# A new order of 662 steps, and 99 unread matmuls of constants between them

## Chip, cores and metric

The kernel runs on one core of a Trainium2 chip. The metric is the device time of one execution in microseconds (us); less is better. TensorE is called PE in the rows, VectorE DVE, ScalarE ACT, GpSimd POOL and SyncE SP.

## What is computed

The input `x` is 8 batches of 128 positions by 128 features; `ctx` has the same shape. Four layers follow each other. Each adds a gated attention block to `x` and then a gated feed-forward block:

```
x = x + tanh(g_xattn[l]) * xattn_l(layernorm(x), ctx)     # l = 0..3
x = x + tanh(g_ffn[l])   * ffn_l(layernorm(x))
```

- layer 0: a matrix-memory attention with exponential input and forget gates and 8 heads (stages `x0_*`), then a mixture of 8 experts, two per token, with a capacity (`f0_*`);
- layer 1: a linear layer on `x` and the mean of the context (`x1_*`), then a feed-forward block whose activations are rounded to 16 bits by a scale taken over the whole tensor, and whose weights are rounded to 4 bits (`f1_*`, weights by `w8_*`);
- layer 2: a masked self-attention (`a_*`) and a cross-attention (`b_*`) of 16 heads with a projection and three norms, then 8 experts (`f2_*`);
- layer 3: a cross-attention of 16 heads (`c_*`), then 8 small experts and a shared one (`f3_*`).

## The kernel before

All of it lives in SBUF; the weights come in by DMA in one fixed list that SP issues at the start. The work is cut into 662 steps, each a stage and an item (a batch 0 to 7, an expert with a half of the batches, or a half). A step is carried out by all engines that have work in it: PE makes products in PSUM, ACT and DVE read them, POOL does reciprocal roots of the norms and the low halves of split numbers.

The order of the steps is written out by hand in the table `PLACE` (lines 81 to 127): for each stage, the places of its items. `schedule()` sorts the steps by it, and each engine walks this one list and carries out its part of every step in turn. So an engine never overtakes within its own part: what stands behind a waiting instruction waits too. The places also fix PSUM: `Banks` hands out the eight banks in rotation, in the order of the steps. `banks.take` (line 184) makes PE wait until the reader of whoever had the bank eight units before is done.

Steps that the prediction speaks of:

- `x0_split`, `x0_stack`, `x0_score`, `x0_value`, `x0_back`, `x0_group`: one batch of attention 0. PE transposes stacks (lines 789, 797), multiplies a mask of constants and scores (805, 809, 707), values (707), transposes back (834); ACT copies and exponentiates between, DVE multiplies, normalises. The bank of `x0_back` is freed only by `x0_group`, on DVE (line 1507).
- `split0`, `split2`: for each expert, ACT rounds the up weights of layer 0 or 2 to f16 (line 1141) and POOL subtracts (line 643). `split_out`: the same of the down weights (lines 1147, 650).
- `w8`: PE transposes the rounded weights of `f1` (line 749), three blocks of three transposes.
- `router`: PE transposes an 8-row matrix (line 754); it waits for the DMA group that ends with it.
- `x1_z`, `x1_t`, `x1_out`, `f1_z`, `f1_t`: norms, transposes (line 720), products (lines 711, 901, 902) of layer 1.
- `f1_scale`, `f1_up`, `f1_gate`, `f1_prod`, `f1_out`, `f1_down`: a maximum over all, then products (line 707), rounding chains on DVE, ACT and POOL, and the product down (line 926).
- `f2_route`, `f3_route`, `f3_gt`, `f3_gate`, `f3_down`: routing logits (line 707), transposed gates (861), gates spread over the rows (707), products down (1065 to 1070).

Of the kernel before, what the change touches and what calls it, by code (L numbers as in the profile page):

```python
# [78 lines left out]


PLACE = {
# [19 lines left out]
    "a_stack": [265, 268, 273, 284, 287, 299, 314, 319], "a_max": [269, 278, 280, 289, 296, 310, 318, 331],  # L101
    "a_again": [277, 282, 292, 301, 312, 321, 326, 345], "a_exp": [279, 288, 295, 308, 316, 330, 338, 350],
    "a_av": [285, 294, 304, 315, 323, 340, 352, 359], "b_kv": [286, 298, 306, 325, 328, 343, 355, 371],
    "a_back": [290, 305, 309, 327, 336, 349, 362, 372], "a_wt": [297, 311, 324, 335, 344, 356, 366, 377],
    "a_wo": [302, 317, 329, 339, 348, 364, 374, 382], "a_norm": [307, 322, 333, 342, 351, 368, 376, 389],
    "b_qt": [313, 332, 346, 357, 363, 380, 390, 402], "b_q": [320, 337, 354, 360, 378, 387, 394, 405],
    "b_stack": [334, 347, 361, 379, 386, 396, 403, 415], "b_max": [341, 353, 367, 385, 393, 400, 408, 423],
    "b_again": [358, 369, 381, 392, 406, 412, 424, 445], "b_exp": [365, 373, 391, 399, 417, 422, 433, 450],
    "b_av": [370, 384, 395, 410, 426, 428, 440, 454], "b_back": [375, 397, 398, 414, 429, 431, 446, 459],
    "b_wt": [383, 401, 407, 421, 438, 444, 453, 470], "b_wo": [388, 404, 411, 425, 442, 452, 461, 474],  # L110
    "b_norm": [409, 413, 419, 434, 451, 468, 475, 481], "b_ft": [416, 420, 432, 436, 456, 472, 479, 488],
    "b_f": [418, 430, 435, 441, 464, 476, 483, 492], "b_last": [427, 439, 443, 449, 469, 485, 491, 497],
# [7 lines left out]
    "c_stack": [541, 544, 554, 568, 590, 598, 602, 615], "c_max": [546, 556, 559, 575, 594, 604, 612, 619],  # L120
    "c_again": [555, 560, 564, 584, 603, 611, 621, 627], "c_exp": [558, 562, 573, 593, 610, 618, 624, 631],
    "c_av": [565, 569, 578, 600, 616, 623, 632, 635], "c_back": [571, 581, 591, 606, 625, 628, 636, 640],
    "c_wt": [580, 589, 597, 614, 629, 638, 642, 645], "c_wo": [585, 592, 601, 617, 633, 641, 644, 647],
    "f3_z": [599, 607, 609, 620, 637, 649, 651, 652], "f3_t": [608, 613, 622, 626, 646, 650, 653, 654],
    "f3_route": [630, 655], "f3_up": [634, 656], "f3_gt": [639, 658], "f3_gate": [643, 659], "f3_down": [648, 660],
    "f3_back": [657, 661],
}


# [29 lines left out]
def psum_units(stage, item):  # L159

    if stage == "x0_gate":
        return ["gates"] if item == 0 else []
    return UNITS.get(stage, [])


class Banks:
# [79 lines left out]
def gated_stack(nc, t):  # L246
    order = schedule()
    with ExitStack() as ctx:
# [21 lines left out]
        identb = sb("identb", [P, P], BF16)  # L270
        ones = sb("ones", [P, P])
        tri = sb("tri", [P, P])
        maskT = sb("maskT", [P, 4, P], BF16)
# [44 lines left out]
        w1 = late[:, 0:2 * D]  # L318
# [13 lines left out]
        router = sb("router", [NE, D])  # L332
# [115 lines left out]
        banks = Banks(order, psum, full, free)  # L448
# [253 lines left out]
        def _(pe):  # L702
# [3 lines left out]
            def one(out, a, b_):  # L706
                return mm_(out, a, b_, start=True, stop=True)  # L707
# [12 lines left out]
                banks.fill(tr(u[:, 0:P], z[:, b, :], ident[:, :]), key, b, "u")  # L720

            for stage, b in order:
                if stage == "setup":
                    pe.wait_ge(sem("ident_ready"), 1)
                    loaded(pe, "x")
                    for i in range(2):
                        u = banks.take(pe, "setup", 0, f"ctx{i}")
# [4 lines left out]
                    u = banks.take(pe, "setup", 0, "gate_w")  # L732
# [3 lines left out]
                elif stage == "w1":  # L736
                    loaded(pe, "l1")
                    u = banks.take(pe, stage, b, "u")
# [4 lines left out]
                    u = banks.take(pe, stage, b, "bq")  # L743
                    banks.fill(one(u[0:2, 0:D], b1c[:, :], wB[:, 0, :]), stage, b, "bq")
                elif stage == "w8":
                    pe.wait_ge(sem("w8_ready"), b + 1)
                    u = banks.take(pe, stage, b, "u")
# [3 lines left out]
                elif stage == "router":  # L751
                    loaded(pe, "l1")
                    u = banks.take(pe, stage, b, "u")
# [15 lines left out]
                elif stage == "x0_forget":  # L769
                    pe.wait_ge(sem("const_ready"), 1)  # L770
                    pe.wait_ge(sem("log_forget"), 1)
                    u = banks.take(pe, stage, 0, "csum")
# [7 lines left out]
                elif stage == "x0_stack":  # L780
# [12 lines left out]
                    for i, st in enumerate((ast, mst)):  # L793
                        for j in range(4):
                            h = b * H0 + 2 * j
# [979 lines left out]
```

## Time and profile before

| | us |
|---|---|
| median of 3 runs | 508.0 (506.18 to 508.94) |
| the profiled execution | 510.06 |
| its span, first to last instruction | 508.1 |
| mean granted TensorE clock, as a share of full speed | 0.892 |

PE is busy for 398.8 us of the span, DVE for 389.2, ACT for 318.5, POOL for 258.7.

The span is what the rows describe. The 2 us between it and the profiled execution's time lie before the first and after the last instruction. "PEclk" in the rows is the clock that TensorE was granted, 1.00 being 2.4 GHz and 0.50 being 1.2 GHz.

### The profile page before, as it was taken

The page shows a single profiled execution, that of the slowest core. Times are in us where ns is not written, and L with a number is a line of the kernel's source. Part 1 is how long each engine was busy: PE and PEld are TensorE (multiplying, and loading weights), DVE is VectorE, ACT ScalarE, POOL GpSimd, SP SyncE. Part 2 cuts the span into 40 slices and gives each one's busy share as a digit, 9 for nine tenths or more (in the row PEclk, how much of TensorE's full clock was granted, in tenths as well). Part 3 has the DMA queues.
Part 4 walks back from the last instruction along what each step waited for, and adds up shares of the span by engine and source line. Part 5 has one row for each costly group of instructions (what it writes and reads, how often), then busy time and mean ns, then how long its engine had stood idle before and what let it go on. Part 6 is the DMA issues. An engine that isn't in the chain of part 4 may idle for free.

```text
span 508.1 us, 11365 instructions
## 1 busy us (share of the span) xinstructions
PE 398.8 (78%) x4113; PEld 257.6 (51%) x4113; DVE 389.2 (77%) x1061; ACT 318.5 (63%) x664; POOL 258.7 (51%) x415
## 2 busy tenths in 40 slices
PE   1637577899999769003999999888978999899986
PEld 1624343456666533002656667665555666666432
DVE  5556876998798776677976888988998869887742
ACT  1249767655555137733699989865547567989550
POOL 2554778865476573760944641154764775231200
PEclk9999955599999658655999999987999999999998
DMA  6950000290000000000000000000000000000001
GB/s 203 227 43 4 3 0 2 63 255 2 2 1 1 1 0 1 0 1 0 1 3 3 1 4 3 1 3 1 1 1 1 2 1 2 3 2 3 2 5 37
DMA packets 26002, 11.28 MB, mean 22 GB/s; under 512 B 16358, under 2 KB 22876, under 8 KB 25948
## 3 DMA queue, kind: packets, MB, share of 16 engines
q1 hardware_dynamic: 25948, 10.56, 8.5%
q8 instruction: 34, 0.56, 0.4%
q14 instruction: 20, 0.16, 0.1%
HBM read 10.03 MB, written 0.52 MB: 21 GB/s over the span
## 4 chain that ended last, share of the span: by engine, by line
PE 42%; DVE 30%; ACT 11%; POOL 8%; issue 6%; DMA 1%; SPq 1%; DVEq 0%; ACTq 0%
PE psum L707 12%; PE psum L889 5%; DVE qs L1693 4%; PE psum L876 2%; PE psum L874 2%; PE psum L875 2%; ACT phase L1268 2%; POOL work L656 2%; DVE at L1597 2%; DVE work L1585 2%; PE psum L1070 2%; DVE z L1315 2%; POOL rstd L562 2%; DVE stats L1307 2%; PE psum L714 2%
## 5 line engine op out<-in xcount | busy, mean ns | idle before, releaser
L656 POOL TENSOR_TENSOR work<-work 128x512 f16<-128x512 f32 x64 | 73.7, 1174 | 41.8 <-ACT work L1156 41.8
L560 POOL TENSOR_SCALAR vr<-mv 128x1 f32<-128x1 f32 x88 | 19.7, 224 | 93.2 <-DVE mv L1309 92.3
L1095 ACT ACTIVATE phase<-psum 128x1024 f16<-128x1024 f16 (+2 forms) x60 | 50.8, 862 | 22.1 <-PE psum L707 10.6
L1693 DVE TENSOR_REDUCE qs<-psum 128x4 f16<-128x512 f32 x96 | 59.6, 688 | 4.4 <-PE psum L980 3.8
L1156 ACT ACTIVATE work<-work 128x512 f16<-128x512 f32 x64 | 37.8, 628 | 29.7 <-DVE work L1585 25.4
L889 PE MATMUL psum<-wout,work 128*128 128x128 f16 x768 | 48.9, 222 | 8.8 <-POOL work L656 7.1
L562 POOL TENSOR_TENSOR rstd<-vr,mhalf 128x1 f32<-128x1 f32 x88 | 50.2, 571 | 7.3
L889 PEld LDWEIGHTS psum<-wout,work 128*128 128x128 f16 x768 | 45.4, 99 | 15.0 <-POOL work L656 9.3
L874 PE MATMUL psum<-zTh,split 128*128 128x512 f16 x128 | 51.2, 400 | 0.9 <-DVE work L1585 0.8
L1268 ACT ACTIVATE phase<-psum 128x512 f32<-128x512 f32 x96 | 49.7, 614 | 2.7 <-PE psum L707 2.2
L875 PE MATMUL psum<-zTl,split 128*128 128x512 f16 x128 | 51.2, 400 | 0.0
L876 PE MATMUL psum<-zTh,split 128*128 128x512 f16 x128 | 51.1, 399 | 0.0
L1209 ACT ACTIVATE work<-psum 128x512 f32<-128x512 f32 x64 | 37.0, 593 | 22.3 <-PE psum L876 20.4
L1585 DVE TENSOR_TENSOR work<-work,psum 128x512 f32<-128x512 f32 x64 | 41.6, 679 | 6.8 <-ACT work L1209 5.6
L1597 DVE SCALAR_TENSOR_TENSOR at<-psum,gate,at 128x128 f32<-128x128 f32 x112 | 31.2, 340 | 6.8 <-PE psum L889 6.8
L1095 ACT ACTIVATE zT<-psum 128x128 f32<-128x128 f32 x64 | 17.5, 282 | 28.2 <-PE psum L720 27.8
L1315 DVE TENSOR_SCALAR z<-x,mv,rstd 128x128 f32<-128x128 f32 x64 | 25.2, 402 | 12.9 <-POOL rstd L562 12.6
L720 PE MATMUL psum<-ident,z 128*128 128x128 f32 x64 | 20.7, 354 | 11.9 <-DVE z L1315 9.5
L643 POOL TENSOR_TENSOR split<-stage_f,split 128x512 f16<-128x512 f32 x16 | 18.9, 1186 | 20.6 <-ACT split L1141 20.6
L707 PE MATMUL psum<-phase,late 128*32 128x128 f32 x768 | 27.7, 288 | 0.3
L637 POOL TENSOR_SCALAR_AFFINE_SELECT phase<-phase 128x512 f32<-128x512 f32 x32 | 19.2, 628 | 11.1 <-ACT phase L1268 11.1
L909 PE MATMUL psum<-ident,mx 128*1 128x128 f32 (+1 forms) x4 | 1.4, 359 | 29.3 <-DVE mx L1653 18.1
(336 smaller groups left out, 987.1 us busy)
## 6 DMA issues: line engine op xcount, KB each, us to landing
stage_f<-in_L_ffn_W_in SPq DMA_DIRECT2D x1, 2048.0 KB, 11.4
stage_f<-in_L_ffn_w SPq DMA_DIRECT2D x1, 2048.0 KB, 8.4
x<-in_x SPq DMA_DIRECT2D x1, 512.0 KB, 4.2
c<-in_ctx SPq DMA_DIRECT2D x1, 512.0 KB, 5.4
w<-in_L_ffn_W SPq DMA_DIRECT2D x2, 256.0 KB
out<-x SPq DMA_DIRECT2D x8, 64.0 KB, 1.6
phase<-in_L_ffn_w_up SPq DMA_DIRECT2D x1, 192.0 KB
phase<-in_L_ffn_w_gate SPq DMA_DIRECT2D x1, 192.0 KB
```

The costliest lines, as they stand in the source:

```text
L562: ch.do(pool.tensor_tensor(rstd[:, col:col + 1], vr[:, col:col + 1], mhalf[:, 0:1], ALU.pow), sem("rstd_ready"))
L656: ch.do(pool.tensor_tensor(hidl[:, n % 2, k, :], act[:, n % 2, k, :], hidh[:, n % 2, k, :], ALU.subtract), sem("hid_low"))
L707: return mm_(out, a, b_, start=True, stop=True)
L874: mm_(u, winh[stage[:2]][:, e, f:f + P], xh, start=True, stop=False)
L875: mm_(u, winh[stage[:2]][:, e, f:f + P], xl, start=False, stop=False)
L876: last = mm_(u, winl[stage[:2]][:, e, f:f + P], xh, start=False, stop=True)
L889: last = mm_(u[:, j * D:(j + 1) * D], h_[:, n % 2, k, j * P:(j + 1) * P], wout16[:, w_, e, k, :], start=(k == 0 and i == 0), stop=(k == 1 ...
L1095: ch.do(A(out, view(u), ACT.Copy), banks.freed(stage, b, name))
L1268: ch.do(A(pT[:, n % 2, j, :, :], u, ACT.Exp, scale=scale), banks.freed(stage, b, f"t{j}"))
L1585: ch.do(tt(act[:, n % 2, k, :], act[:, n % 2, k, :], u, ALU.mult), free_of(stage, b, f"g{k}"))
L1597: ch.do(stt(acc[:, bb, :], ps, s, acc[:, bb, :], ALU.mult, ALU.add), fr)
L1693: ch.do(v.tensor_reduce(groups(qs[:, b, :, 3 * DA:3 * DA + 1], 4)[:, j], u, AX.X, ALU.max, negate=True), free_of(stage, b, f"s{j}"))
```

## The change

The table `PLACE` is replaced: 584 of the 662 steps get another place, by 4 places in the mean, 31 of them by more than 10. The step list and the work in each step stay. A second table `WARM` names 54 steps; ahead of each of them PE issues one to six matmuls, 99 in all, each of `identb` (128x128 bf16, constant) with `maskT` (128x512 bf16, constant) into the first bank of the step that follows. The step's own first matmul overwrites the bank, so nobody reads these products. They wait for that bank, ahead of the waits for the step's data.

```diff
 PLACE = {
...
-    "x0_split": [27, 35, 39, 42, 46, 50, 59, 65], "x0_forget": [34], "x0_stack": [36, 37, 43, 48, 52, 61, 69, 78],
-    "x0_score": [38, 40, 47, 53, 58, 67, 75, 87], "x0_value": [41, 45, 54, 55, 66, 79, 83, 91],
-    "x0_back": [44, 51, 57, 62, 74, 82, 86, 94], "x0_group": [49, 56, 60, 71, 77, 92, 93, 96], "router": [63],
-    "split0": [64, 76, 88, 89, 99, 100, 102, 104], "f0_z": [68, 70, 72, 80, 84, 97, 98, 101],
-    "f0_t": [73, 81, 85, 90, 95, 106, 107, 108], "w1": [103],
...
-    "w8_back": [138, 148, 191], "w8": [147, 158, 226], "x1_norm": [149, 157, 167, 171, 186, 187, 189, 199],
...
-    "f1_t": [185, 202, 205, 212, 216, 217, 218, 224], "split_out": [207, 220, 225, 228, 229, 235, 247, 252],
-    "split2": [221, 222, 223, 231, 233, 243, 248, 447], "f1_scale": [227], "f1_up": [230, 232, 234, 236, 237, 238],
-    "f1_gate": [239], "f1_prod": [240], "scale_rows": [241], "f1_out": [242],
-    "f1_down": [244, 245, 246, 251, 254, 255, 261, 263], "x2_z": [249, 250, 253, 260, 264, 270, 271, 281],
...
+    "x0_split": [28, 30, 39, 43, 47, 55, 62, 68], "x0_forget": [35], "router": [36],
+    "x0_stack": [37, 38, 44, 50, 59, 64, 72, 79], "x0_score": [40, 41, 46, 56, 63, 70, 78, 88],
+    "x0_value": [42, 48, 51, 61, 69, 76, 84, 89], "x0_back": [45, 52, 60, 67, 73, 82, 86, 91],
+    "x0_group": [49, 57, 66, 71, 81, 90, 92, 95], "split0": [53, 74, 87, 97, 98, 99, 102, 104],
+    "f0_z": [54, 65, 75, 77, 83, 93, 96, 103], "f0_t": [58, 80, 85, 94, 100, 101, 107, 108], "w1": [105],
...
+    "split_out": [184, 201, 222, 233, 234, 235, 244, 258], "f1_t": [191, 210, 211, 215, 217, 221, 226, 227],
+    "split2": [200, 213, 218, 219, 228, 231, 236, 271], "w8": [214, 223, 230], "scale_rows": [220],
+    "f1_scale": [229], "f1_up": [232, 237, 238, 239, 240, 241], "f1_gate": [242], "f1_prod": [243], "f1_out": [245],
+    "f1_down": [246, 247, 249, 250, 254, 257, 261, 267], "x2_z": [248, 251, 252, 255, 263, 264, 272, 276],
...
 }
...
+WARM = {
+    ("x0_stack", 0): 1, ("x0_stack", 5): 5, ("x0_stack", 6): 2, ("x0_score", 0): 1, ("x0_score", 1): 1,
+    ("x0_score", 2): 1, ("x0_score", 3): 2, ("x0_score", 4): 1, ("x0_score", 5): 2, ("x0_score", 6): 1,
+    ("x0_score", 7): 1, ("x0_back", 0): 1, ("x0_back", 4): 1, ("x0_back", 5): 1, ("f0_t", 0): 2, ("f0_t", 1): 2,
+    ("f0_t", 3): 2, ("f0_t", 7): 1, ("f0_count", 0): 1, ("w8", 2): 6, ("x1_t", 3): 1, ("x1_t", 4): 4,
+    ("x1_t", 5): 2, ("x1_t", 6): 1, ("x1_t", 7): 2, ("x1_out", 1): 3, ("x1_out", 2): 2, ("f1_t", 0): 2,
+    ("f1_t", 5): 1, ("f1_t", 6): 1, ("f1_t", 7): 4, ("f1_gate", 0): 5, ("f1_prod", 0): 1, ("f1_out", 0): 4,
+    ("a_max", 3): 1, ("a_wt", 0): 1, ("a_kv", 6): 1, ("a_wo", 5): 1, ("b_kv", 7): 1, ("b_stack", 7): 1,
+    ("b_again", 5): 2, ("b_again", 7): 5, ("b_exp", 6): 1, ("b_av", 5): 1, ("b_f", 3): 2, ("f2_route", 0): 1,
+    ("f2_t", 4): 2, ("c_max", 1): 1, ("c_exp", 1): 2, ("c_wo", 2): 1, ("c_wo", 6): 1, ("f3_route", 1): 2,
+    ("f3_gt", 1): 1, ("f3_gate", 1): 3,
+}
...
             for stage, b in order:
+
+                for _ in range(WARM.get((stage, b), 0)):
+                    u = banks.take(pe, stage, b, psum_units(stage, b)[0])
+                    one(u, identb[:, :], maskT[:, :, :].rearrange("p h q -> p (h q)"))
```

## Rows read from the trace of the kernel before

**Rows 1.** The page: granted clock in 40 slices, in tenths of full speed.

```profile
PEclk9999955599999658655999999987999999999998
```

**Rows 2.** The page: shares of the chain that ended last, by engine.

```profile
PE 42%; DVE 30%; ACT 11%; POOL 8%; issue 6%; DMA 1%; SPq 1%; DVEq 0%; ACTq 0%
```

**Rows 3.** Busy time by stretch: length, busy by engine, clock, DMA share, GB/s.

```profile
38.00:63.00 25.00, 17.42 (x276) 10.91 (x274) 18.12 (x59) 21.28 (x48) 14.87 (x25) 1.00 0.01 4
63.00:101.00 38.00, 29.41 (x169) 15.43 (x170) 29.57 (x78) 26.31 (x58) 31.37 (x43) 0.56 0.06 15
...
162.00:189.00 27.00, 17.63 (x103) 12.78 (x102) 20.91 (x71) 8.20 (x25) 16.86 (x32) 0.64 0.00 1
...
206.00:241.00 35.00, 4.65 (x19) 3.90 (x20) 26.52 (x39) 17.97 (x19) 17.62 (x11) 0.52 0.00 0
241.00:333.00 92.00, 87.66 (x1346) 61.12 (x1349) 75.81 (x209) 78.90 (x182) 42.48 (x86) 0.98 0.01 2
...
480.00:508.00 28.00, 21.14 (x59) 8.87 (x57) 10.54 (x39) 8.40 (x14) 1.60 (x4) 0.87 0.07 19
```

**Rows 4.** PE alone by single microseconds: length, busy, clock, DMA, GB/s.

```profile
64.00:65.00 1.00, 0.00 (x0) 0.50 0.00 0
...
480.00:481.00 1.00, 1.00 (x3) 0.71 0.00 0
```

**Rows 5.** PE's instructions in order, attention 0; in brackets the idle time before.

```profile
45.85 0.60 PE L805 MATMUL psum<-maskT,identb 128*128 128x512 bf16 x2 [0.85 <-ACT phase L1095]
...
65.51 0.61 PE L797 MATMUL psum<-ident,work 128*128 128x128 f16 x4 [3.30 <-DVE t L1507]
...
67.67 1.03 PE L805 MATMUL psum<-maskT,identb 128*128 128x512 bf16 x2 [0.48 <-ACT phase L1095]
```

**Rows 6.** The chain that ended last, 63 to 101 us: start, length, piece.

```profile
65.51 1.05 PE psum L797 x8
...
100.70 0.58 PE psum L707
```

**Rows 7.** Instructions of PE in order, 162 to 202 us.

```profile
162.50 1.50 PE L889 MATMUL psum<-wout,work 128*128 128x128 f16 x24
166.12 2.53 PE L889 MATMUL psum<-wout,work 128*128 128x128 f16 x24 [2.12 <-POOL work L656]
...
176.58 0.28 PE L711 MATMUL psum<-bias,minus 2*128 2x128 f16 x1
...
178.16 0.28 PE L711 MATMUL psum<-bias,minus 2*128 2x128 f16 x1
...
189.29 12.74 PE L707 MATMUL psum<-phase,w8T 128*128 128x512 f32 x24 [3.29 <-DVE phase L1621]
```

**Rows 8.** The chain that ended last, 240 to 247 us.

```profile
240.23 0.53 ACT split L1141
...
240.83 1.16 POOL split L643
...
245.30 1.11 POOL split L643
```

**Rows 9.** PE's instructions: routing and wide products at either clock.

```profile
347.80 1.72 PE L707 MATMUL psum<-routerT,zT 128*128 128x8 f32 x8
...
465.74 0.76 PE L707 MATMUL psum<-wg,zT 128*128 128x8 f32 x6
...
469.08 3.60 PE L707 MATMUL psum<-zT,w 128*128 128x512 f32 x8
```

**Rows 10.** PE's 512-column matmuls that follow each other, at full clock.

```profile
159.33 0.38 PE L875 MATMUL psum<-zTl,split 128*128 128x512 f16 x1
159.54 0.38 PE L876 MATMUL psum<-zTh,split 128*128 128x512 f16 x1
```

**Rows 11.** SP's issue of `router`, and the DMA share (second last column) afterwards.

```profile
22.33 0.34 SPq L542 DMA_DIRECT2D router<-in_L_ffn_router_w  x1
...
26.00:27.00 1.00, 1.00 0.13 7
```

More of the change, by code:

```diff
@@ L81 @@
 PLACE = {
[19 rows of a table removed]
[L101 to L110, printed above, removed]
@@ L111 @@
-    "b_norm": [409, 413, 419, 434, 451, 468, 475, 481], "b_ft": [416, 420, 432, 436, 456, 472, 479, 488],
-    "b_f": [418, 430, 435, 441, 464, 476, 483, 492], "b_last": [427, 439, 443, 449, 469, 485, 491, 497],
[7 rows of a table removed]
-    "c_stack": [541, 544, 554, 568, 590, 598, 602, 615], "c_max": [546, 556, 559, 575, 594, 604, 612, 619],
-    "c_again": [555, 560, 564, 584, 603, 611, 621, 627], "c_exp": [558, 562, 573, 593, 610, 618, 624, 631],
-    "c_av": [565, 569, 578, 600, 616, 623, 632, 635], "c_back": [571, 581, 591, 606, 625, 628, 636, 640],
@@ L123 @@
[L123 to L126, printed above, removed]
[19 rows of a table added]
+    "a_stack": [266, 273, 277, 283, 287, 295, 312, 319], "a_max": [275, 284, 286, 296, 299, 308, 317, 328],
+    "a_again": [281, 289, 293, 300, 307, 318, 331, 337], "a_exp": [285, 292, 298, 305, 314, 326, 339, 348],
@@ new lines @@
+    "a_av": [290, 297, 303, 316, 322, 341, 349, 355], "b_kv": [291, 301, 309, 323, 332, 351, 356, 366],
+    "a_back": [294, 304, 313, 327, 338, 354, 358, 368], "a_wt": [302, 310, 330, 335, 342, 360, 369, 382],
+    "a_wo": [306, 320, 333, 340, 353, 367, 379, 388], "a_norm": [315, 325, 343, 346, 363, 378, 383, 394],
+    "b_qt": [321, 329, 344, 359, 370, 380, 387, 398], "b_q": [324, 334, 352, 364, 375, 385, 391, 409],
+    "b_stack": [336, 347, 357, 371, 389, 397, 400, 425], "b_max": [345, 350, 361, 374, 395, 402, 407, 428],
@@ new lines @@
+    "b_again": [362, 365, 373, 399, 412, 420, 421, 446], "b_exp": [372, 377, 393, 404, 415, 426, 430, 452],
+    "b_av": [376, 384, 403, 408, 429, 432, 450, 459], "b_back": [381, 392, 406, 417, 434, 438, 455, 466],
+    "b_wt": [386, 396, 410, 424, 437, 448, 463, 472], "b_wo": [390, 405, 416, 427, 442, 453, 469, 475],
+    "b_norm": [401, 414, 422, 433, 449, 461, 478, 480], "b_ft": [411, 419, 436, 441, 456, 467, 484, 490],
+    "b_f": [413, 423, 439, 443, 462, 476, 487, 498], "b_last": [418, 435, 444, 445, 470, 489, 491, 502],
[7 rows of a table added]
@@ new lines @@
+    "c_stack": [541, 548, 561, 570, 583, 595, 601, 610], "c_max": [543, 552, 568, 574, 589, 600, 607, 616],
+    "c_again": [551, 562, 575, 585, 598, 609, 617, 627], "c_exp": [556, 565, 581, 591, 605, 611, 621, 633],
+    "c_av": [567, 572, 588, 597, 614, 619, 629, 637], "c_back": [573, 579, 593, 613, 620, 624, 634, 642],
+    "c_wt": [586, 599, 604, 618, 628, 631, 639, 646], "c_wo": [592, 603, 608, 623, 630, 635, 644, 648],
+    "f3_z": [594, 612, 622, 626, 640, 641, 649, 652], "f3_t": [606, 615, 625, 632, 645, 650, 653, 654],
@@ L127 @@
+    "f3_route": [636, 655], "f3_up": [638, 657], "f3_gt": [643, 658], "f3_gate": [647, 659], "f3_down": [651, 660],
+    "f3_back": [656, 661],
 }
```

33 rows, old and new, of the table PLACE are left out of this document.

## The prediction

> **What bounds the kernel now.** I read the chain that ended last first, by engine. TensorE holds 42% of it and VectorE 30%, ScalarE and GpSimd the rest [rows 2]. So no engine is the bound throughout, and a change has to be priced stretch by stretch. Then the granted clock in slices [rows 1]: it falls to 0.5 or near it in slices 6 to 8 and 14 to 19, and dips later. The mean of 0.892 over 508.1 us means 508.1 x 0.108 x 2 = 110 us at 1.2 GHz. Third, the stretches [rows 3], where the reader should ask of each slow stretch whether TensorE's work there is on the chain. From 206 to 241 us it is not: the clock is 0.52, but TensorE works only 4.65 of 35 us, waiting for the rounding chains. So about 34 of the 110 us are worth nearly nothing. From 63 to 101 us (0.56) and from 162 to 189 us (0.64) TensorE works 29.4 of 38 and 17.6 of 27 us, handing batches round with the other engines. There a slow matmul is partly on the path. From 241 to 333 us TensorE works 87.7 of 92 us at 0.98; there is no clock to win and little room for extra matmuls.
>
> What goes before a fall is seen in single instructions. TensorE waits 3.30 us for VectorE ahead of the matmul at 65.51 [rows 5], and the clock is 0.50 at 64 us [rows 4]. That wait is one of order: the second bank of `x0_stack` 6 (place 69) is that of `x0_back` 3, which `x0_group` 3 frees two places later, at 71. A 2.12 us wait stands at 166.12 [rows 7]. But a fall also comes at 480 us with TensorE busy the whole microsecond [rows 4], on transposes and products with few rows just before. Keeping TensorE busy is therefore not the same as keeping its clock.
>
> **The cost of one unread matmul.** It has the form of line 805's (the same operands). Two 512-column matmuls in a row start 0.21 us apart at full clock [rows 10], and twice that, 0.43, at half; the pair of line 805 takes 0.60 and 1.03 us at the two clocks [rows 5]. 99 of them are 99 x 0.21 = 20.8 us of TensorE at full clock. Where they fill idle time they cost nothing; behind the bank wait and ahead of data that has arrived, each costs its 0.21 to 0.43. The bounds of this unknown are 0 and 20.8 us (some 30 with the first two stretches at half clock).
>
> **Attention 0, 38 to 101 us (29 unread matmuls).** Nine pieces of TensorE on the chain in the slow part sum to 7.05 us, of which the first and last are shown [rows 6]. Line 805 took 0.60 warm and 1.03 cold [rows 5], a ratio of 0.58, so a held clock gives 7.05 x 0.42 = 3.0 us. The rest of the chain there is on engines whose clock does not change. The new order puts `x0_stack` 6's banks behind work that is long done, so the 3.30 us wait goes. I count 1.0 of it, with 0 and 3.3 as bounds, since VectorE is busy 29.6 of 38 us and is late next. Two waits of the same kind stand in the new table: `f0_t` 1 (place 80) needs the bank that `x0_group` 4 (81) frees, with two unread matmuls behind it, and `x0_value` 7 (89) that of `x0_group` 5 (90). Before there were three such places, so this is no clear win. The cost: 29 x 0.21 = 6.1 us into 63 - 46.8 = 16.2 us of idle time [rows 3]; I take a quarter as exposed, 1.5 us. Net -2.5. `router`, moved from place 63 to 36, makes TensorE wait for a DMA group much earlier, ahead of the whole attention. SP issues its last transfer at 22.33 and the DMA engines have fallen to 0.13 of their time at 26 us [rows 11], while the waits of `x0_forget` keep TensorE beyond that: cost 0. If the transfer were late, everything would stand behind it.
>
> **Layer 1 up to its products, 162 to 202 us (23 unread matmuls and 6 before `w8` 2).** The last `f0_down` took 2.53 us where the one before took 1.50 [rows 7]: -1.0. In `x1_out` two batches start 1.58 us apart at half clock (the rows of line 711 [rows 7]); at full clock this would be about 0.92, but VectorE, busy 20.9 of 27 us [rows 3], then sets the pace. I take 0.2 us a batch for five batches, -1.0, with 0 and -3.3 (5 x 0.66) as bounds. `split2` 0 and `split_out` 0 and 1 now stand at places 200, 184 and 201, in POOL's queue ahead of norm roots that VectorE waits for. At 1.16 us for a `split2` [rows 8] that is +0.7 (0 to 1.9). `f1_up` ran 24 passes in 12.74 us; eight such passes at full clock take 3.60 us [rows 9], so 24 take 10.8: -1.9. The six matmuls before `w8` 2, and that step itself, lie in the 3.29 us in which TensorE waits for VectorE [rows 7], 6 x 0.43 = 2.6 us even at half clock: cost 0. Of the other 23, `f1_t` 7's four stand right ahead of a maximum over all batches; I take a sixth of 23 x 0.21 = 4.8 as exposed, +0.8. Net -2.4.
>
> **Rounding chains and `f1_down`, 206 to 250 us (10 unread matmuls).** They run just after `f1_up`, `f1_prod` and a small product, while the next steps wait for others: 0, and no gain either. The order does more. The chain shows a rounding on ScalarE and two subtractions on GpSimd, 0.53 + 1.16 + 1.11 us, between `f1_down` and the norm roots queued behind them [rows 8]: `split2` 5 and 6, at places 243 and 248. In the new table they stand at 231 and 236, and `split2` 7 at 271, so none is left there. That is 2.8 us; `f1_down` at half clock then paces, and I take -2.3 (0 to -2.8).
>
> **Layers 2 and 3.** Eight routing products take 1.72 us cold [rows 9], and 8/6 x 0.76 = 1.0 warm: -0.7, with `f2_route` and `f2_t` 4 carrying three unread matmuls. From 480 to 508 us the clock is 0.87 [rows 3], so 28 x 0.13 x 2 = 7.3 us run at half and cost at most 3.6. Only the second half of layer 3 has unread matmuls in its gaps (6), and the first fall came without a gap [rows 4], so -1.0 (0 to -3.6). The 22 in attentions `a`, `b`, `c` go where TensorE is nearly full: 22 x 0.21 = 4.6, half of it exposed, +2.3. All else that is reordered I set to 0, with 3 us either way.
>
> **Sum.** -2.5 - 2.4 - 2.3 - 0.7 - 1.0 + 2.3 = -6.6 us (gains 11.2, exposed matmuls 4.6). Against the profiled execution's 510.06 (span 508.1) that is 503.5; against the median of the runs, 508.0, it is 501.4.
>
> The Trainium skill says in "TensorE: Matmul & The Clock Gate", Part 4, that transposes do not count as a busy TensorE in the way matmuls do. The fall at 480 us with TensorE busy [rows 4] agrees. By that rule a stretch mostly of transposes can lose its clock in spite of the filled gaps, which is the first rival below; without that fall's stretch the sum would be -5.6.
>
> **Rivals.** *The clock is held in half the places.* The clock's terms are 3.0 + 1.0 + 1.0 + 1.9 + 0.7 + 1.0 = 8.6; with half of them, 508.0 - 2.3 = 505.7. For it: one or two matmuls (0.2 to 0.4 us) against waits of 1 to 3 us, and the fall without a wait. *The clock falls as before.* Then the order gives 1.0 + 2.3 - 0.7 = 2.6, and the unread matmuls cost 2 x (1.5 + 0.8) + 2.3 = 6.9: 512.3, slower. It decides the sign once less than a quarter of the clock's terms comes. *The queue.* A matmul that waits for its bank holds everything behind it; the 3.30 us wait [rows 5] shows how an occupied bank stalls all later work. If all 99 came onto the path, 508.0 - 11.2 + 20.8 = 517.6; the sign turns at 11.2 / 0.21 = 53 of the 99. Against it: most of the 54 banks were freed five places or more before.
>
> The same page's Part 3, "What overlaps and what doesn't", has matmuls in strict order, none overtaking; the wait in [rows 5] agrees, and by it this rival is possible.
>
> *All of the gain, nothing exposed.* 508.0 - 11.2 = 496.8, or 494.5 with all of the 3.3 us wait. For it: TensorE idles 16 us in attention 0 alone.
>
> **Chances and range.** The forecast (499 to 504.5) 0.45, half the clock 0.20, no clock 0.10, the queue 0.07, the full gain 0.18. The range that leaves out no more than 2 in 10 is 494.5 to 509. A difference below 0.5%, 2.5 us, can't be told from none here. Faster by more: 0.45 + 0.18 and a fifth of the half-clock case, 0.67; within: 0.16; slower: 0.17.
>
> **What would show it.** In the profile after: the clock near 1.00 from 63 to 101 and from 162 to 189 us; no wait of 3 us before `x0_stack` 6; `f1_up` in 10.8 to 11.5 us; no line 643 between `f1_down` and its roots; the lowest clock still between the rounding steps; idle time before the unread matmuls' successors, not moved to after them. I would be wrong if the falls come at other places, or if VectorE, next in line, takes the whole gain in attention 0 and layer 1. Also if the reordered attentions, which I set to 0, gain or lose several microseconds of their own.

## Result: 20 us faster, three times the forecast

| | before | after |
|---|---|---|
| median, us | 508.0 (506.2 to 509.3, 10 runs) | 487.8 (486.8 to 489.8, 9 runs) |
| the profiled execution / its span, us | 510.06 / 508.1 | 488.45 / 486.3 |
| mean granted clock | 0.892 | 0.942 |

The ratio is 0.9608, with a 95% interval of 0.9589 to 0.9628: 19.9 us less. The forecast was 6.6 us less, 501.4, and its range of 494.5 to 509 does not hold the result. The direction was right; the size was not, and neither was where it comes from. All ratios here leave out executions over 1.5% above the fastest of the same kernel (three of the ten of e2 below, two of the twelve of e9, one of the twelve of e11), which the medians do hold.

First the page of the changed kernel: the clock in slices, the chain by engine, and the unread matmuls as a group (count, busy us, mean ns, idle before).

```profile
PEclk9999997799999999555999999899999999999999
PE 47%; DVE 25%; ACT 11%; POOL 8%; issue 6%; DMA 1%; SPq 1%; DVEq 0%; ACTq 0%
L721 PE MATMUL psum<-maskT,identb 128*128 128x512 bf16 x99 | 31.5, 396 | 1.4 <-DVE t L1525 1.4
```

Against [rows 1] the fives of slices 6 to 8 and the six of slice 14 are gone; the three fives left are the rounding chains. The time at 1.2 GHz is 486.3 x 0.058 x 2 = 56 us, where it was 110. TensorE's share of the chain rose from 42% to 47% and VectorE's fell from 30% to 25% [rows 2]. If a better clock were all of it, TensorE's share would have fallen. That is the first sign that something else happened.

The same stretches as in [rows 3], shifted to the same work (length, busy by engine, clock):

```profile
38.00:63.00 25.00, 20.35 (x295) 12.46 (x295) 20.55 (x62) 21.36 (x48) 18.02 (x31) 1.00 0.01 2
63.00:93.50 30.50, 20.00 (x169) 10.75 (x167) 26.40 (x72) 24.78 (x55) 28.60 (x39) 0.87 0.05 13
152.00:177.60 25.60, 20.67 (x145) 12.98 (x143) 22.95 (x81) 10.08 (x28) 20.16 (x36) 1.00 0.00 1
194.00:228.00 34.00, 7.30 (x26) 5.15 (x27) 26.58 (x41) 15.69 (x16) 14.71 (x6) 0.51 0.00 0
228.00:320.00 92.00, 87.97 (x1313) 60.54 (x1315) 73.56 (x207) 77.32 (x179) 41.96 (x87) 0.98 0.01 2
460.50:486.30 25.80, 20.14 (x63) 8.69 (x62) 9.46 (x35) 8.34 (x13) 0.78 (x2) 0.91 0.07 21
```

And TensorE's instructions at the places that the prediction named: the stack of batch 6, the last `f0_down`, `f1_up`, the first routing of layer 2, and the products down of layer 3, first and second half.

```profile
65.74 0.39 PE L815 MATMUL psum<-ident,work 128*128 128x128 f16 x4
...
156.62 1.51 PE L907 MATMUL psum<-wout,work 128*128 128x128 f16 x24
...
177.67 10.54 PE L721 MATMUL psum<-phase,w8T 128*128 128x512 f32 x24 [0.78 <-ACT w8T L1113]
...
333.98 0.95 PE L721 MATMUL psum<-routerT,zT 128*128 128x8 f32 x8
...
460.51 5.40 PE L1088 MATMUL psum<-split,w 128*128 128x512 f32 x8
...
477.15 3.70 PE L1088 MATMUL psum<-split,w 128*128 128x512 f32 x8
```

The 3.30 us wait of [rows 5] is gone; `f0_down` takes 1.51 for 2.53 with no 2.12 us before it [rows 7]; `f1_up` 10.54 for 12.74; the routing 0.95 for 1.72 [rows 9]. All this was forecast. The first half of layer 3 is still cold.

**Where the time went.** The run is cut at eight instructions that all kernels have. Each column is the time of one profiled execution; "order alone" and "matmuls alone" are experiments e13 and e2 below.

| stretch, us | before | order alone | matmuls alone | after |
|---|---|---|---|---|
| start to `f0_count` | 100.7 | 95.4 | 100.1 | 93.5 |
| to `f1_up` | 88.6 | 84.0 | 88.0 | 84.2 |
| to the maximum behind it | 14.4 | 13.9 | 14.6 | 12.2 |
| to `f1_down` (roundings) | 34.6 | 34.6 | 34.6 | 34.6 |
| to the first `a_max` | 11.2 | 12.8 | 11.2 | 12.2 |
| to `f2_route` 0 | 98.3 | 95.3 | 100.5 | 97.3 |
| to `f2_route` 1 | 39.2 | 34.7 | 38.5 | 34.5 |
| to `f3_route` 0 | 78.7 | 80.3 | 80.3 | 80.7 |
| to the end | 42.4 | 38.9 | 42.4 | 37.2 |

The new order has most of it. Against it the matmuls gain 1.9 us at the start and 1.7 at `f1_up`, and take 2.0 back in attentions `a` and `b`. The 1.7 at the end is not theirs: e1 below, the same kernel as e13, takes 37.1 us there without any of them. The e13 column also flatters the order: this execution took 491.9 us at a clock of 0.916, while the median of the six is 494.9 and four of them had a clock of 0.899 to 0.904. So by ratios the matmuls are worth more than the 3.5 us that the two columns differ by.

### The profile page after: what moved, and what is told of

Same layout as the page of the kernel before. It is cut to its first block, busy times and chain, and to the rows that moved or that the text cites. A ratio compares the mean times of both kernels' runs of the same rounds, so it can differ in the third digit from the quotient of the medians.

```text
span 486.3 us, 11566 instructions
## 1 busy us (share of the span) xinstructions
PE 399.9 (82%) x4212; PEld 257.0 (53%) x4212; DVE 379.7 (78%) x1061; ACT 318.6 (66%) x664; POOL 259.9 (53%) x415
## 4 chain that ended last, share of the span: by engine, by line
PE 47%; DVE 25%; ACT 11%; POOL 8%; issue 6%; DMA 1%; SPq 1%; DVEq 0%; ACTq 0%
PE psum L721 13%; PE psum L907 6%; PE psum L892 3%; PE psum L893 3%; PE psum L894 3%; POOL work L670 3%; ACT phase L1113 2%; PE psum L998 2%; ACT phase L1286 2%; POOL rstd L576 2%; PE psum L728 2%; PE psum L984 2%; DVE qs L1711 2%; PE psum L1088 2%; DVE work L1603 2%
## 5 line engine op out<-in xcount | busy, mean ns | idle before, releaser
L892 PE MATMUL psum<-zTh,split 128*128 128x512 f16 x128 | 49.6, 387 | 0.2 <-POOL zTl L675 0.2
L893 PE MATMUL psum<-zTl,split 128*128 128x512 f16 x128 | 49.4, 386 | 0.0
L894 PE MATMUL psum<-zTh,split 128*128 128x512 f16 x128 | 49.3, 385 | 0.0
L721 PE MATMUL psum<-maskT,identb 128*128 128x512 bf16 x99 | 31.5, 396 | 1.4 <-DVE t L1525 1.4
L734 PE MATMUL psum<-ident,z 128*128 128x128 f32 x64 | 19.1, 317 | 9.9 <-DVE z L1333 8.7
L721 PE MATMUL psum<-phase,late 128*32 128x128 f32 x768 | 26.6, 277 | 0.2
```

What stands on the lines that cost most here:

```text
L892: mm_(u, winh[stage[:2]][:, e, f:f + P], xh, start=True, stop=False)
L893: mm_(u, winh[stage[:2]][:, e, f:f + P], xl, start=False, stop=False)
L894: last = mm_(u, winl[stage[:2]][:, e, f:f + P], xh, start=False, stop=True)
```

## Experiments

Each of the sixteen ran beside the kernel before on the same chip. A ratio is to those runs, and microseconds behind it are 508.0 times its distance from 1.

### The two halves of the change (e1, e2, e13)

**e1_order_only**, new places, no unread matmul:

```diff
-WARM = { ("x0_stack", 0): 1, ("x0_stack", 5): 5,
...
+WARM = {}
```

> The new table of places, none of the 99 unread matmuls. Theory 1 (the clock is the cause: without the matmuls TensorE idles and falls to half speed as before, so the order by itself brings little): 502 to 508 us, clock 0.88 to 0.91. Theory 2 (the order is the cause, the matmuls are filler): 486 to 491 us.

Measured: 492.5 us, ratio 0.9713 (0.9677 to 0.9750).

**e2_warm_only**, the old `PLACE` with the 99 matmuls:

> The old table of places with the 99 unread matmuls ahead of the same steps. Theory 1 (clock): 493 to 500 us, clock 0.92 or more, the three parts 63 to 101, 162 to 202 and 480 to 508 us shorter. Theory 2 (order): 505 to 512 us, the matmuls costing what they take. If both parts work and add up, this and the order-only kernel together lose 20 us against before.

Measured: 511.7 us (507.5 to 517.3), ratio 1.0045 (1.0014 to 1.0075).

**e13_order_again**, the first once more, with more runs:

> The new table of places without any unread matmul, once more and in more runs: it is the base of the two runs after it. Theory (the first such run, ratio 0.971): 0.971 of before, -14.6 us. Rival (the sum of the four parts alone): -10.7 us, 0.979.

Measured: 494.9 us, ratio 0.9722 (0.9685 to 0.9758).

So the order alone brings some 14 us of the 20. The matmuls alone cost 2.3 us, with 0.7 to 3.8 as the interval. On the new order they are worth 5 to 6 (0.9608 against 0.9713 and 0.9722). The clock rows of e1, then of e2:

```profile
PEclk9999965889999769555999999999999999999989
```

```profile
PEclk9999887799999979555999999999999999899997
```

e1's clock is 0.915, 83 us at 1.2 GHz; e2's is 0.926, 510.2 x 0.074 x 2 = 76 us. By the ratios the kernel with the better clock is 17 us slower. In e2 the granted clock from 63 to 100 us is 0.77 where it was 0.56 [rows 3], and `f0_count` comes 0.6 us earlier. So on the old order a faster TensorE in attention 0 brings next to nothing, net of the matmuls that make it faster; the two were not separated.

### Does the unread work matter, and is there too little of it? (e3, e4, e12)

**e3_narrow** makes each unread matmul 8 columns wide instead of 512. The waits for banks and the instruction count stay.

```diff
-                    one(u, identb[:, :], maskT[:, :, :].rearrange("p h q -> p (h q)"))
+                    one(u[:, 0:8], identb[:, :], maskT[:, 0, 0:8])
```

> The changed kernel with each unread matmul 8 columns wide instead of 512, same place and same bank wait. If what counts is TensorE's activity, this is as the order-only kernel within 2 us and the clock as there. If it is anything else about the extra instructions (their waits for banks, the order in which banks are taken), it stays at 486 to 491 us.

Measured: 495.5 us, ratio 0.9764 (0.9707 to 0.9821), clock 0.915, `f1_up` in 12.24 us.

```profile
183.19 12.24 PE L721 MATMUL psum<-phase,w8T 128*128 128x512 f32 x24 [0.84 <-DVE phase L1639]
```

The gain of the matmuls is gone, and nothing is won over the order alone; the median is even 2 us worse, inside the intervals. So their gain is not a by-product of the added waits or of finer pacing.

**e4_more** adds 27 in the gaps that stayed cold (`f0_count` had 1 before):

```diff
+    ("f0_count", 0): 16, ("f1_down", 0): 6, ("f0_t", 4): 3, ("f3_gate", 0): 3,
```

> The changed kernel with 26 more: 16 instead of 1 ahead of f0_count (4.27 us idle there, then 5 us at half clock), 6 ahead of f1_down 0 (2.62 us idle, then 4.1 us at half clock), 3 ahead of f0_t 4, 3 ahead of f3_gate 0 (3.2 us at half clock in its products). Clock theory: 482 to 485.5 us (-2.2, -1.3 and up to -1.6). If the extra ones come to stand on the path instead: 488 to 492.

Measured: 486.5 us, ratio 0.9586 (0.9541 to 0.9631), clock 0.946: not to be told from the change itself.

**e12_lean** is e4 without the 32 of attentions `a`, `b`, `c` and of the rounding chains:

> The changed kernel with the unread matmuls where they looked useful: those of attentions a, b, c (22) and of the rounding chains (10) left out, and those of the run before that had more of them kept (16 ahead of f0_count, 6 ahead of the first f1_down, 3 ahead of f0_t 4 and of f3_gate 0); 94 in all. Theory: the 22 are exposed at half their time and the 10 do nothing, so -2 us against the run with more (486.5), 484.5. Rival: they hold a clock that is near its limit in a, b and c too, and without them a fall comes at a new place: +1 to +4 us, 488 to 490.

Measured: 488.9 us, ratio 0.9603 (0.9559 to 0.9648). Neither theory is borne out beyond the noise: the 32 could be left out or kept. No version beats the changed kernel by more than the measurement can tell.

### Where on the new order do they pay? (e14, e15)

**e14_warm_att0** keeps the 29 of attention 0 and layer 0's routing:

```diff
+WARM = {k: n for k, n in WARM.items() if k[0].startswith(("x0_", "f0_"))}
```

> The new places with only the 29 unread matmuls of attention 0 and layer 0's routing (x0_stack to f0_count). Theory: the clock held there gives its 2 us up to f0_count and TensorE's later state does not depend on it: -2 us against the order alone. Rival: the clock only moves its falls, and what is won at 63 to 101 us is given back behind it: 0 within 1 us.

Measured: 491.9 us, ratio 0.9690 (0.9669 to 0.9711), 1.6 us under e13.

**e15_warm_layer1** keeps the 29 of layer 1:

```diff
+WARM = {k: n for k, n in WARM.items() if k[0] in ("w8", "x1_t", "x1_out", "f1_t")}
```

> The new places with only the 29 unread matmuls of layer 1 (w8 2, x1_t, x1_out, f1_t). Theory of the prediction: x1_out and f1_up (24 passes in 12.7 us at half clock, 10.5 at full) run at full clock, -2 to -3 us against the order alone, with the fall now after f1_up. Rival: on the new order f1_up is already near full clock without them, or the fall comes all the same: 0 within 1 us.

Measured: 491.8 us, ratio 0.9673 (0.9650 to 0.9696), 2.5 us under e13. The intervals overlap e13's, so the traces have to tell. e14's `f0_count` comes at 94.3 us for 95.4, and from there to the end it takes 394.3 us, as e13 does (394.4): nothing is given back. (e1 took 392.5 there, so two executions of one kernel differ by as much as the matmuls give.) e15's steps from `f0_count` to `f1_up` take 84.0 us, no less than without the matmuls; only `f1_up` gains, 12.2 to 10.54 us:

```profile
180.77 10.54 PE L723 MATMUL psum<-phase,w8T 128*128 128x512 f32 x24 [0.78 <-ACT w8T L1115]
```

Then the 95.3 us from `a_max` to `f2_route` become 97.9. In windows of 3 us e15 has a fall of the clock at 296 us (0.60) and another at 332, the changed kernel one at 305 (0.61); e1, e3, e13 and e14, where `f1_up` took 12.2 us, have none there and take 95.3. e4, without a fall but with the matmuls of `a` and `b`, takes 96.6; e12, without those matmuls but with a fall at 332, 96.7. So each seems to cost some 1.4 us here, and the 2.0 that the changed kernel loses in this stretch would be the two together. Each of these figures is one execution. That the warm `f1_up` causes the later fall is not shown.

### Which part of the order? (e5 to e9, e16)

The new order keeps the same set of steps up to four places (109, 262, 472, 509), so it can be put on piece by piece. Each run has the new places in one piece and the old ones elsewhere, no unread matmul:

```diff
+PLACE = {s: [new[s][i] if first <= p <= last else p for i, p in enumerate(row)] for s, row in old.items()}
```

**e5_order_1** (0 to 109), **e6_order_2** (110 to 262), **e7_order_3** (263 to 509), **e8_order_4** (510 to 661), **e16_order_1_2** (0 to 262):

> No unread matmuls; new places only for the first 110 steps (loading, attention 0, up to f0_route), the old ones after. Both tables hold the same steps there, so the cut is clean. Theory A (each part of the order saves what its own stretch shows between the two traces): -5.2 us, 502.4 against 507.6. Theory B (the parts only shift where the clock falls, so a part alone gives little): within 2 us of before.

> No unread matmuls; new places only for steps 110 to 262 (experts of layer 0, layer 1, start of attention a). Theory A: -3.6 us, 504.0. Theory B: within 2 us of before.

> No unread matmuls; new places only for steps 263 to 509 (attentions a and b and the first half of the experts of layer 2). Theory A: -7.7 us, 499.9. Theory B: within 2 us of before.

> No unread matmuls; new places only for steps 510 to 661 (second half of the experts, attention c, last experts). Theory A: -3.7 us, 503.9. Theory B: within 2 us of before. The four parts should sum to the order-only kernel's -14.6 us (ratio 0.9713), or, if its profiled execution is the measure, to -20.

> The kernel before with the new places for steps 0 to 262 together (the first two of the four parts), no unread matmuls. If the parts add up: -2.3 - 4.7 = -7.0 us, 0.986. If they help each other (layer 1 no longer cold because layer 0 ended differently): -10 us or more, 0.980.

| | ratio | us |
|---|---|---|
| e5, attention 0 and routing | 0.9955 (0.9935 to 0.9975) | -2.3 |
| e6, experts of layer 0, layer 1 | 0.9907 (0.9877 to 0.9938) | -4.7 |
| e7, attentions `a`, `b`, half of layer 2 | 0.9934 (0.9911 to 0.9957) | -3.4 |
| e8, the rest | 0.9995 (0.9969 to 1.0021) | -0.3 |
| e16, the first two together | 0.9837 (0.9813 to 0.9861) | -8.3 |

e16 is the sum of e5 and e6, -7.0, within the error. All four sum to -10.7 against -14.1 and -14.6 measured; each part has an error of 1 to 1.6 us, so a small interaction stays open. The gain is not one trick: it is spread over three of the four pieces. Which steps inside the first two make their 2.3 and 4.7 us was not tried.

e7's piece could be narrowed by the trace. In the kernel before, TensorE waits for GpSimd ahead of four products down of layer 2:

```profile
368.41 1.51 PE L889 MATMUL psum<-wout,work 128*128 128x128 f16 x24 [0.66 <-POOL work L656]
374.38 1.51 PE L889 MATMUL psum<-wout,work 128*128 128x128 f16 x24 [1.08 <-POOL work L656]
380.03 1.51 PE L889 MATMUL psum<-wout,work 128*128 128x128 f16 x24 [1.54 <-POOL work L656]
385.53 1.51 PE L889 MATMUL psum<-wout,work 128*128 128x128 f16 x24 [1.28 <-POOL work L656]
```

**e9_before_f2** puts the new places on steps 473 to 509 alone:

```diff
-    "b_norm": [409, 413, 419, 434, 451, 468, 475, 481],
+    "b_norm": [409, 413, 419, 434, 451, 468, 478, 480],
...
```

> The kernel before with the new places only for steps 473 to 509, the end of attention b and the first routing of layer 2; no unread matmuls. Theory: the 3.3 us that the new places of steps 263 to 509 gave come from the waits of 0.66 to 1.54 us, 4.6 us in sum, that TensorE had ahead of the products down of layer 2 for GpSimd's low halves (line 656), because norm steps stood between up and down on GpSimd; then this small part gives -3 to -4.5 us and those waits fall below 0.3 us each. Rival: the gain is spread over attentions a and b; then this part gives 0 to -1 us and the waits stay.

Measured: 506.0 us, ratio 0.9932 (0.9895 to 0.9969), -3.4 us, all that e7's 247 steps gave. Between the two routings it takes 35.9 us for 39.2, and the waits for GpSimd that are left ahead of products down of layer 2 are:

```profile
366.71 1.51 PE L946 MATMUL psum<-wout,work 128*128 128x128 f16 x24 [0.19 <-POOL work L709]
375.62 1.51 PE L946 MATMUL psum<-wout,work 128*128 128x128 f16 x24 [0.18 <-POOL work L709]
393.85 1.51 PE L946 MATMUL psum<-wout,work 128*128 128x128 f16 x24 [0.18 <-POOL work L709]
```

What was expected came: 4.6 us of waits became 0.6. The steps that moved are mostly norm steps (`b_norm`, `b_ft`, `b_last`) that stood on VectorE and GpSimd between a product up and its product down. The same group over the whole run, before and after (busy us, mean ns, idle before and its releasers):

```profile
L889 PE MATMUL psum<-wout,work 128*128 128x128 f16 x768 | 48.9, 222 | 8.8 <-POOL work L656 7.1 <-issue 1.1 <-DVE work L1585 0.4
```

```profile
L907 PE MATMUL psum<-wout,work 128*128 128x128 f16 x768 | 49.0, 222 | 0.9 <-POOL work L670 0.8
```

7.9 us of TensorE's idle time went here. With the order alone (e13) the group stands at 1.5, so 7.3 of them are the order's. Idle time is not yet time: only for layer 2 was it tried, where e9 has 4.0 us less of it (8.8 to 4.8) and is 3.4 us faster. The 2.12 us of layer 0 have another cause. GpSimd had no norm step in its way there; it waited for ScalarE ahead of the last expert's two subtractions:

```profile
163.69 2.38 POOL L656 TENSOR_TENSOR work<-work 128x512 f16<-128x512 f32 x2 [1.52 <-ACT work L1156]
```

Between the last two products down TensorE had nothing to do but wait. The new table puts both `x1_out` 0 and 1 there, and in e6 and e13 the wait is 0.70 us.

### Two single moves of the prediction (e10, e11)

**e10_stack6** moves one step behind `x0_group` 3, which frees the bank:

```diff
-    "x0_stack": [36, 37, 43, 48, 52, 61, 69, 78],
+    "x0_stack": [36, 37, 43, 48, 52, 61, 71.5, 78],
```

> The kernel before with one step moved: x0_stack 6 from place 69 to behind x0_group 3 (place 71). No unread matmuls. Theory of the prediction: the 3.30 us wait for that bank goes, -1.0 us (0 to -3.3), and if the wait is what lowers the clock, the fall at 64 us goes too and up to 3 us more with it. Rival: VectorE is late next and takes it all, and the clock falls all the same: 0, within 0.5 us.

Measured: 509.3 us, ratio 1.0018 (0.9990 to 1.0047). TensorE's row there:

```profile
66.75 0.61 PE L797 MATMUL psum<-ident,work 128*128 128x128 f16 x4 [1.86 <-DVE t L1507]
```

The edit does not do what was expected of it. Only `f0_z` 1 and `x0_group` 3 lie between the old place and the new one. They are work of VectorE and GpSimd, and `x0_stack` is work of TensorE and ScalarE, so every engine's own list stays as it was. So do the banks: the second bank of `x0_stack` 6 is still that of `x0_back` 3, and TensorE still waits for line 1507. e10 is the kernel before, run once more. That the wait is 1.86 us for 3.30, the start 66.75 for 65.51 and `f0_count` at 101.0 for 100.7 shows by how much two executions of one program differ.

What this bank wait costs alone was therefore not tried. On the new order the step takes another bank and the wait ahead of it is gone, but TensorE's other waits for `x0_group` from 38 to 101 us remain: all of them sum to 10.4 us in the kernel before and to 7.0 in e5, which is 2.3 us faster.

**e11_split56** takes two roundings out of `f1_down`:

```diff
-    "split2": [221, 222, 223, 231, 233, 243, 248, 447],
+    "split2": [221, 222, 223, 231, 233, 235.3, 235.6, 447],
```

> The kernel before with two steps moved: split2 5 and 6 (a rounding on ScalarE, a subtraction of 1.1 us on GpSimd each) from between the f1_down steps to just behind split_out 5 (place 235), where the new table has them. No unread matmuls. Prediction: -2.3 us (0 to -2.8), since they stood on the chain ahead of the norm roots. Rival, after the profile of the changed kernel, where f1_down to the first a_max took 12.2 us in place of 11.2 with both moved: f1_down at half clock paces this stretch, 0 within 0.5 us.

Measured: 511.0 us, ratio 1.0018 (0.9982 to 1.0055). From `f1_down` to the first `a_max` it takes 11.24 us, where it took 11.21. The two subtractions are gone from the chain, and what stands on it now is TensorE, whose clock is 0.50 for the first 3 us of these products and which has no gap in them. The same 36 products took 5.81 us in the kernel before:

```profile
237.47 5.91 PE L926 MATMUL psum<-w8T,split 128*128 128x128 f32 x36 [2.62 <-DVE split L1672]
```

## Why the prediction was wrong

**The step that failed** is "All else that is reordered I set to 0, with 3 us either way". Of the reordering the prediction counted 1.0 (bank wait) + 2.3 (`split2`) - 0.7 (GpSimd in layer 1) = 2.6 us. Measured are 14 (e1, e13). How much of the 14 is clock (with the order alone 110 us at 1.2 GHz became 83) and how much plain waiting was not separated. The largest term that it did count is nil when tried alone (e11), and the bank wait was never tried alone (e10).

What it missed was in part in the rows that it had read: the 2.12 us behind the low halves of GpSimd at 166.12 [rows 7]. It was put down as something ahead of a fall of the clock. It was one of a series of waits for the same line, 7.1 us in the page's groups. Four of them, 4.6 us in layer 2 at full clock, had a cause in the table: norm steps between a product up and its product down. Their removal gave 3.4 us (e9). The prediction looked for moved steps where the clock was low, and never asked at full clock, in layer 2, what the products waited for. The other pieces of the order gave 2.3 us (e5) and 4.7 (e6), where the prediction had from reordering 1.0 and -0.7, and beside that 1.0 for the last `f0_down`. What makes up these two stays open in part.

**The size of the clock.** Its terms were 8.6 us less 4.6 exposed, 4.0 net. On the new order the matmuls are worth 5 to 6. That this is near is luck in part: two of the terms (`f0_down`, `f2_route`) come without any matmul, and others are smaller than forecast. On the old order the matmuls are worth -2.3. The prediction priced them against the old order's trace, where e2 shows that they do not pay. Term by term:

- *Attention 0*, clock 3.0: matmuls on the old order 0.6, on the new one 1.1 (e14) to 1.9 (the table). Over-sized. The prediction's own last paragraph named VectorE, next in line, as what could take the gain; that it did is likely from its 26.4 busy us of 30.5, but not shown.
- *Bank wait*, 1.0: not tried alone, since e10 left it in place. All of the new order in attention 0 gives 2.3 (e5).
- *Last `f0_down`*, 1.0: it takes 1.51 us, as forecast, in e1 too, from the order.
- *`x1_out`*, 1.0: 0 from the matmuls (e15 needs 84.0 us up to `f1_up`, as e13). `f1_up`, 1.9: 2.2 in the trace. Right, and it needs the matmuls: 12.2 us without them.
- *`split2`*, 2.3: 0 (e11). `f1_down`, which starts at half clock, paces, which the prediction had named as the limit and priced at half a microsecond in place of all of it. In the changed kernel this stretch takes 1.0 us more than before.
- *`f2_route`*, 0.7: 1.72 became 0.95. Right in size, but e13 has 0.96, so the unread matmuls are not needed for it.
- *Layer 3*, 1.0: 1.7 for the second half's products down (5.40 to 3.70), but it can't be given to the matmuls or to the order: without matmuls e1 has 3.70 and e13, the same kernel, 5.40. The first half's fall remains at 461 us.
- *Exposed in `a`, `b`, `c`*, 2.3: about 1.4 in `a` and `b` by the trace of e4 against e13; by the medians e12, without them, is no faster than e4. Over-sized, then, and perhaps nothing.
- *Rounding chains*, 0: 34.6 us in all four columns. Right.
- *`router` at place 36*, 0: TensorE has no wait for a transfer there. Right.

**The rivals.** The one that ended on the slower side, "the clock falls as before", did not come true for the change. But its core, that the unread matmuls cost more than they give, is what e2 measures on the old order. The queue of bank waits cost little: 1.4 us of idle time stand ahead of the 99.

**Why order and clock help each other** can be said in part. With the waits for VectorE and GpSimd shorter, TensorE holds more of the chain (49% in e1, with the order alone, for 42%), so its clock counts for more. That fits -2.3 turning into +5 or 6; no run separates it from the other explanation, that the 99 were simply placed for the gaps of the new order.

## What to carry to other kernels

Before pricing a new order, list for every costly group what ended the idle time ahead of it, over the whole run, and look at which foreign steps stand between producer and consumer on the engine named. A wait that is found at one place is seldom alone. A granted clock is no time: 34 us less at half clock went with 2 us more on one order, 27 us less with 5 fewer on another, so ask first whether TensorE is on the chain. And work taken off the chain (2.8 us, e11) gives nothing if the next engine is late by as much; what is late next has to be priced too. Before a step is moved, look which engines have work in it and in the steps that it passes: if they are not the same ones, no engine's list changes, and neither does the program (e10).

## What the runs showed of the hardware

Two of VectorE's norm instructions, which read two tensors of SBUF, take three times as long beside GpSimd's subtraction of 128x512. GpSimd of the kernel before, two subtractions:

```profile
355.49 2.32 POOL L656 TENSOR_TENSOR work<-work 128x512 f16<-128x512 f32 x2 [5.02 <-ACT work L1156]
```

and VectorE in the same time:

```profile
355.28 0.35 DVE L1320 SCALAR_TENSOR_TENSOR t<-c,mv,rows 128x128 f32<-128x128 f32 x1
355.67 1.13 DVE L1322 SCALAR_TENSOR_TENSOR t<-t,rstd,rows 128x128 f32<-128x128 f32 x1
356.72 1.24 DVE L1320 SCALAR_TENSOR_TENSOR t<-c,mv,rows 128x128 f32<-128x128 f32 x1
358.00 0.35 DVE L1322 SCALAR_TENSOR_TENSOR x<-t,rstd,x 128x128 f32<-128x128 f32 x1
```

The same instruction takes 0.35 or 1.1 to 1.2 us. The two long ones end 0.15 us behind the first subtraction (355.49 + 1.16 = 356.65) and behind the second (357.81). In the changed kernel they stand behind the subtractions, which end at 355.57:

```profile
353.30 2.27 POOL L670 TENSOR_TENSOR work<-work 128x512 f16<-128x512 f32 x2 [0.41 <-ACT work L1174]
```

```profile
355.66 0.35 DVE L1338 SCALAR_TENSOR_TENSOR t<-c,mv,rows 128x128 f32<-128x128 f32 x1
356.05 0.35 DVE L1340 SCALAR_TENSOR_TENSOR x<-t,rstd,x 128x128 f32<-128x128 f32 x1
```

Over the run these two lines took 8.7 + 5.2 + 4.5 = 18.4 us before and 5.7 + 3.6 + 2.9 = 12.2 after. VectorE's busy time of the whole run fell from 389.2 to 379.7. So an order can make work shorter, not only hide it. How much of e9's 3.4 us is this, and how much the plain queue, was not separated. The Trainium skill says in "SBUF — State Buffer", section "SBUF: two separate sides", that a VectorE instruction with two SBUF inputs and a GpSimd one that reads SBUF exclude each other for a whole instruction; these rows agree, 0.35 against 1.13 and 1.24 us.

The granted clock fell with TensorE busy in new places as well. At 460.5 us the changed kernel's products take 5.40 us with no idle time before them, as did those of the kernel before at 480 [rows 4] (5.33). And between these two rows, where TensorE's longest pause is 0.39 us, the same four transposes are suddenly at half speed (the clock is 1.00 up to 303 us and 0.50 from 304 to 307):

```profile
300.25 0.39 PE L984 MATMUL psum<-ident,ks 128*128 128x128 f16 x4
...
305.73 0.63 PE L984 MATMUL psum<-ident,ks 128*128 128x128 f16 x4
```

Between executions of kernels that are the same up to that point, the falls shift: `f0_count` comes at 97.9 to 101.0 us in seven that have the old order of attention 0 without unread matmuls, and at 94.8 to 96.8 in five that have the new one. A single profile is good to about 1.5 us for such a stretch, and a term of 1 us can only be tried by many runs.
